# A delta-rule solve spread over four output quarters, and a scan accumulation that begins with the first state instead of the skip term

## The edit

In the solve each head pair h // 2 gets its own quarter of the PSUM partitions for a given block row (`place`), so consecutive matmuls of a block row write four different quarters. The right side multiplies by all 128 rows of `XT` (zero off the diagonal blocks) to reach those quarters. The copy of a block row into `U` becomes four instructions of one head pair each; for the last 9 items VectorE does two of them. On ScalarE the copy of block row 1 moves ahead of the roots. The identity matmul that added the residual and the matmul that added `b2` leave TensorE; two small VectorE additions take their place. The load of the last group's problems no longer stands behind the store of the last inverses but one. In the scans `y_ps` begins with the first state's product, the skip term is added at states 5 and 9, and `finish` works on halves.

```diff
+        def place(i, r):
+            g = (i + r) % NB
+            return slice(BLK * g, BLK * (g + 1))
+        def shared(j):
+            return j >= ITEMS + 2 - LAG
...
-                stores_after.update({GROUP * g + 6: g for g in range(1, ITEMS // GROUP - 1)})
+                stores_after.update({GROUP * g + 6: g for g in range(1, ITEMS // GROUP - 2)})
...
-                store_inverses(ITEMS // GROUP - 1)
+                for g in (ITEMS // GROUP - 2, ITEMS // GROUP - 1):
+                    store_inverses(g)
...
-                def rows_of_u(i):
-                    nc.scalar.activation(U[BLK * i:BLK * (i + 1), :, :], RU8[BLK * i:BLK * (i + 1)], ACT.Copy).then_inc(s["u_done"], 1)
+                def rows_of_u(i, j):
+                    for r in range(HH // 2 if shared(j) else HH):
+                        last = nc.scalar.activation(U[BLK * i:BLK * (i + 1), 2 * r:2 * r + 2, :], RU8[place(i, r), 2 * r:2 * r + 2, :], ACT.Copy)
+                    last.then_inc(s["u_done"], 1)
...
                 for t in TURNS:
+                    if front(b):
+                        act.wait_ge(s["u_mm"], 3 * b + 1)
+                        rows_of_u(1, b)
                     if feeds(e) or again(f + 2):
                         pair_roots(t, pairs_until(t))
...
+                def rows_of_u(i, j):          # on VectorE
+                    for r in range(HH // 2, HH):
+                        last = nc.vector.tensor_copy(U[BLK * i:BLK * (i + 1), 2 * r:2 * r + 2, :], RU8[place(i, r), 2 * r:2 * r + 2, :])
+                    last.then_inc(s["u_shared"], 1)
...
+                        nc.vector.tensor_tensor(m.res[:, e, :], m.res[:, e, :], w["b2"][:, :], ALU.add).then_inc(s["b2_done"], 1)
...
+                        nc.vector.tensor_tensor(m.h[:, e, :], m.h[:, e, :], m.res[:, e, :], ALU.add).then_inc(s["kept"], 1)
...
-                            last = nc.tensor.matmul(RU8[rows, h, :], XT[rows, j % SLOTS, h, rows], vb[rows, j % LAG, h, :], start=(h == 0),
+                            last = nc.tensor.matmul(RU8[place(i, h // 2), h, :], XT[:, j % SLOTS, h, rows], vb[:, j % LAG, h, :], start=(h == 0),
                                                     stop=False, skip_group_check=True)
...
-                    for h in range(H):
-                        last = nc.tensor.matmul(RU8[BLK * i:BLK * (i + 1), h, :], nBT[0:BLK * i, h, BLK * (i - 1):BLK * i], U[0:BLK * i, h, :],
+                    for q in range(2):
+                        for r in range(HH):
+                            h = 2 * r + q
+                            last = nc.tensor.matmul(RU8[place(i, r), h, :], nBT[0:BLK * i, h, BLK * (i - 1):BLK * i], U[0:BLK * i, h, :],
...
-                    if j >= BATCH:
-                        nc.tensor.matmul(out_ps, m.ident, m.res[:, j - BATCH, :], start=True, stop=False)
...
-                    nc.tensor.matmul(down_ps, m.ones_row[0:1, 0:P], w["b2"][:, :], start=True, stop=False)
...
+    SKIP_AT = (5, 9)
...
                     if n == 2 and c > 0:
-                        finish(c - 1)
+                        finish(c - 1, 1)
...
+                        if f == 0 and n == 1 and c > 0:
+                            finish(c - 1, 0)
...
                 def accumulate(k, f):
                     c, cols, n = turn(k)
                     if f == 0:
-                        if n == 0:
-                            skip_path(c)
                         pe.wait_ge(s["hc_done"], k + 1)
-                    last = nc.tensor.matmul(y_ps[:, f, :], m.ident, hc[:, k % 2, f, :], start=False, stop=(n == NSTATE - 1), skip_group_check=True)
+                    if n == 0 and c > 0:
+                        pe.wait_ge(s["y_done"], HALVES * (c - 1) + f + 1)
+                    last = nc.tensor.matmul(y_ps[:, f, :], m.ident, hc[:, k % 2, f, :], start=(n == 0), stop=(n == NSTATE - 1), skip_group_check=True)
...
+                    if n == SKIP_AT[f]:
+                        skip_path(c, f)
```

More of the change, by code:

```diff
@@ L674, in delta_rule_stage @@
                             "blocks_out blocks_in multiplied subtracted selected inv_done inv_out xt_in0 xt_in1 xt_in2 xt_in3 "
-                            "bt_mm bt_done r_mm u_done u_mm o_mm o_done out_mm out_done "
-                            "xf_done tf_mm tf_done up_mm up_done down_mm ffn_done")
+                            "bt_mm bt_done r_mm u_done u_shared u_mm o_mm o_done out_mm out_done "
+                            "b2_done kept xf_done tf_mm tf_done up_mm up_done down_mm ffn_done")
     xt_in = [s["xt_in%d" % k] for k in range(SLOTS)]
@@ L726, in again, with shared_until @@
             return BATCH <= j < ITEMS
+        def shared(j):
+            return j >= ITEMS + 2 - LAG
+        def shared_until(i, j):
+            return NB * (j - (ITEMS + 2 - LAG)) + i + 1
         def pairs_until(t):
@@ L842, in _ @@
                     if front(b):
-                        for i in (1, 2):
-                            act.wait_ge(s["u_mm"], 3 * b + i)
-                            rows_of_u(i)
+                        act.wait_ge(s["u_mm"], 3 * b + 2)
+                        rows_of_u(2, b)
                     if front(f - 1):
@@ L854, in _ @@
                         act.wait_ge(s["u_mm"], 3 * b + 3)
-                        rows_of_u(3)
+                        rows_of_u(3, b)
                     if front(f):
@@ L885, in _ @@
                             act.wait_ge(s["o_mm"], n)
-                        rows_of_u(0)
+                        rows_of_u(0, n)
             @block.vector
@@ L940, in _ @@
                 for t in TURNS:
-                    f, b, e = t, t - LAG, t - LAG - 1
+                    f, b, n, e = t, t - LAG, t - LAG + 1, t - LAG - 1
+                    if front(b) and shared(b):
+                        for i in range(1, NB):
+                            dve.wait_ge(s["u_mm"], 3 * b + i)
+                            rows_of_u(i, b)
+                    if front(n) and shared(n):
+                        dve.wait_ge(s["r_mm"], n + 1)
+                        dve.wait_ge(s["o_mm"], n)
+                        rows_of_u(0, n)
                     if front(f - 1):
@@ L962, in _ @@
                                                 ALU.subtract, ALU.mult).then_inc(s["xf_done"], 1)
+                        dve.wait_ge(s["xf_done"], e + 1)
+                        nc.vector.tensor_tensor(m.res[:, e, :], m.res[:, e, :], w["b2"][:, :], ALU.add).then_inc(s["b2_done"], 1)
                     if front(f):
@@ L997, in _ @@
                         dve.wait_ge(s["out_mm"], b + 1)
+                        if b >= BATCH:
+                            dve.wait_ge(s["kept"], b - BATCH + 1)
                         to = m.res if b < BATCH else m.h
@@ L1001, in _ @@
                         dve.wait_ge(s["down_mm"], e + 1)
+                        dve.wait_ge(s["b2_done"], e + 1)
                         nc.vector.tensor_tensor(m.res[:, e, :], down_ps, m.res[:, e, :], ALU.add).then_inc(s["ffn_done"], 1)
+                        dve.wait_ge(s["ffn_done"], e + 1)
+                        nc.vector.tensor_tensor(m.h[:, e, :], m.h[:, e, :], m.res[:, e, :], ALU.add).then_inc(s["kept"], 1)
                 dve.wait_ge(s["out_done"], ITEMS)
@@ L1067, in block_row @@
                     pe.wait_ge(s["u_done"], NB * j + i)
+                    if shared(j):
+                        pe.wait_ge(s["u_shared"], shared_until(i - 1, j))
                     if i == 1:
                         pe.wait_ge(s["bt_done"], 2 * j + 2)
-                    for h in range(H):
-                        last = nc.tensor.matmul(RU8[BLK * i:BLK * (i + 1), h, :], nBT[0:BLK * i, h, BLK * (i - 1):BLK * i], U[0:BLK * i, h, :],
-                                                start=False, stop=(i == NB - 1 and h == H - 1), skip_group_check=True)
+                    for q in range(2):
+                        for r in range(HH):
+                            h = 2 * r + q
+                            last = nc.tensor.matmul(RU8[place(i, r), h, :], nBT[0:BLK * i, h, BLK * (i - 1):BLK * i], U[0:BLK * i, h, :],
+                                                    start=False, stop=(i == NB - 1 and h == H - 1), skip_group_check=True)
                     last.then_inc(s["u_mm"], 1)
@@ L1076, in read_out @@
                     pe.wait_ge(s["u_done"], NB * j + NB)
+                    if shared(j):
+                        pe.wait_ge(s["u_shared"], shared_until(NB - 1, j))
                     for h in range(H):
@@ L1085, in output @@
                         pe.wait_ge(s["out_done"], j)
-                    if j >= BATCH:
-                        nc.tensor.matmul(out_ps, m.ident, m.res[:, j - BATCH, :], start=True, stop=False)
                     for h in range(HH):
-                        last = nc.tensor.matmul(out_ps, OT[:, h, :], w["out"][j // BATCH][:, h, :], start=(h == 0 and j < BATCH), stop=(h == HH - 1))
```

(43 more changed lines are left out.)

## What the kernel has to compute

```python
def delta_rule(q, k, v, beta):            # 8 heads of 64, 16 sequences of 128 steps, two layers
    def step(W, inp):
        qt, kt, vt, bt = inp
        wk = jnp.einsum('bhde,bhe->bhd', W, kt)
        v_new = bt * (vt - wk)
        W = W + jnp.einsum('bhd,bhe->bhde', v_new, kt)
        return (W, jnp.einsum('bhde,bhe->bhd', W, qt))
...
def step(h, inp):                         # the scan: 256 channels, 16 states
    dt_t, B_t, C_t, u_t = inp
    h = jnp.exp(dt_t[..., None] * A) * h + (dt_t * u_t)[..., None] * B_t[:, None, :]
    return (h, jnp.einsum('bcn,bn->bc', h, C_t))
...
y = ys.transpose(1, 0, 2) + u * Dp        # u * Dp is the skip term
y = y * _silu(z)
```

## The kernel as it stood

| what | us |
|---|---|
| time, median of 3 runs (lowest to highest) | 2398.32 (2391.72 to 2401.63) |
| the profiled execution: its time, its span | 2404.5, 2402.8 |
| busy in the span: PE, DVE, ACT, POOL | 1909.1, 1449.5, 1037.7, 1120.3 |
| `block_row`, all 1536 matmul instructions, first and last start | 304.5 to 781.1 |
| PE busy in 450 to 500 us (granted clock 1.00) | 49.67 of 50 |
| PE busy in 700 to 750 us (granted clock 0.88) | 37.59 of 50 |
| PE idle for the inverses' load (`fw_XT`), 660 to 790 us | 7.0 |
| DVE idle before the LSTM's hidden state (L1722) in all, 12 times | 30.9 |

### Its profile

One profiled execution on the slowest core, in us unless ns is written; L12 is line 12 of the kernel. 1 busy time (PEld: TensorE's weight loads), 2 busy tenths in 40 slices (PEclk: granted clock), 3 DMA queues, 4 the chain that ended last, 5 costly groups with the idle time before them and its releaser, 6 DMA issues. The chain is left out here.

```text
span 2402.8 us, 39406 instructions
## 1 busy us (share of the span) xinstructions
PE 1909.1 (79%) x14058; PEld 1253.9 (52%) x14058; DVE 1449.5 (60%) x2678; ACT 1037.7 (43%) x2420; POOL 1120.3 (47%) x1094
## 2 busy tenths in 40 slices
PE   6996799999987567947657777599986799974991
PEld 4554577778776347934212224266652466642550
DVE  3657866655600401223789896699968799954552
ACT  1662244444433403412756565555547455551110
POOL 3100735554461040041169991399961699934005
PEclk9997899999998557968779998599998799986995
DMA  7000211111110006810022220122210222201662
GB/s 286 1 1 11 46 28 31 36 23 37 37 31 19 9 33 179 225 52 25 2 60 85 75 70 2 30 77 76 73 39 2 64 72 75 72 16 48 196 184 66
DMA packets 196265, 149.77 MB, mean 62 GB/s; under 512 B 93363, under 2 KB 155403, under 8 KB 194554
## 3 DMA queue, kind: packets, MB, share of 16 engines
q1 hardware_dynamic: 191482, 138.61, 20.3%
q0 software_dynamic: 4608, 8.86, 1.2%
HBM read 108.80 MB, written 39.19 MB: 62 GB/s over the span
## 5 line engine op out<-in xcount | busy, mean ns | idle before, releaser
L1628 POOL TENSOR_TENSOR mc_hc<-mc_states,mc_c_sb 128x1024 f32<-128x1024 f32 x192 | 451.4, 2351 | 62.6 <-DVE mc_states L1718 53.8
L1718 DVE TENSOR_TENSOR_SCAN mc_states<-psum,mc_dbu 128x512 f32<-128x512 f32 x384 | 459.3, 1216 | 13.8 <-ACT psum L1639 6.4
L1756 PE MATMUL psum<-mc_hc,ident 128*128 128x512 f32 x768 | 412.4, 634 | 51.7 <-POOL mc_hc L1628 51.7
L1639 ACT ACTIVATE psum<-dt,a 128x508 f32<-128x508 f32 x384 | 261.3, 686 | 19.4 <-DVE mc_states L1718 18.5
L787 POOL TENSOR_TENSOR fw_tmp<-zeros 128x30 f32<-128x30 f32 (+14 forms) x240 | 120.0, 500 | 252.0 <-DMA zeros<-fw_blocks 233.8
L1618 POOL TENSOR_TENSOR mc_dbu<-dtu,mc_b_sb 128x384 f32<-128x384 f32 x192 | 191.2, 997 | 13.6 <-ACT mc_b_sb L1646 13.6
L1756 PEld LDWEIGHTS psum<-mc_hc,ident 128*128 128x128 f32 x768 | 123.9, 193 | 117.9 <-POOL mc_hc L1628 73.4
L1704 DVE TENSOR_TENSOR mc_dbu<-psum,dtu 128x640 f32<-128x640 f32 x192 | 153.6, 800 | 7.3 <-PE psum L1733 7.0
L791 POOL TENSOR_TENSOR zeros<-zeros,fw_tmp 128x30 f32<-128x30 f32 (+14 forms) x240 | 135.6, 565 | 18.8
L1646 ACT ACTIVATE mc_b_sb<-psum 128x192 f32<-128x192 f32 x192 | 63.3, 330 | 167.6 <-PE psum L1739 167.0
L824 ACT ACTIVATE fw_U<-psum 32x512 f32<-32x512 f32 x128 | 75.2, 588 | 135.1 <-PE psum L1071 79.6
(11 more groups left out here) (441 smaller groups left out, 4162.8 us busy)
## 6 DMA issues: line engine op xcount, KB each, us to landing
mc_c_sb<-c_rows SPq DMA_DIRECT2D x192, 256.0 KB, 3.2
e_w<-in_L_ffn_ew SPq DMA_DIRECT2D x64, 256.0 KB, 3.2
slots_x<-zeros SPq DMA_DIRECT2D x12, 1024.0 KB, 12.7
e_x<-slots_x SPq DMA_DIRECT2D x96, 128.0 KB, 2.3
slots_y<-e_y SPq DMA_DIRECT2D x96, 128.0 KB, 2.0
e_w<-in_L_ffn_w SPq DMA_DIRECT2D x64, 128.0 KB, 2.3
fw_blocks<-fw_A SPq DMA_DIRECT2D x128, 32.0 KB, 1.7
zeros<-fw_blocks SPq DMA_DIRECT2D x8, 512.0 KB, 3.7
```

The costliest lines, as they stand in the source:

```text
L1628: nc.gpsimd.tensor_tensor(hc[:, k % 2], states[:, k % 2], c_sb[:, k % AHEAD, :].unsqueeze(1).to_broadcast([P, HALVES, GT]), ALU.mult).then ...
L1639: nc.scalar.activation(decay4[:, f, :, 1:P], z["dt"][:, f, cols].rearrange("p (b t) -> p b t", b=GS)[:, :, 1:P], ACT.Exp, scale=z["a"][:, ...
L1718: nc.vector.tensor_tensor_scan(out=states[:, k % 2, f, :], data0=decay_ps[:, f, :], data1=dbu[:, k % 2, f, :], initial=0.0, op0=ALU.mult, ...
L1756: last = nc.tensor.matmul(y_ps[:, f, :], m.ident, hc[:, k % 2, f, :], start=False, stop=(n == NSTATE - 1), skip_group_check=True)
```

## Measured

The kernel now needs 2.8% less time.

The changed kernel took 2331.43 us (median of 10 runs) beside 2401.86 us for the kernel before in the same session: ratio 0.9724, 95% interval 0.9691 to 0.9757, faster. Its profiled execution took 2332.05 us with a span of 2330.3 us, 72.5 us less than the span of before. Some executions were longer at a lower mean granted clock (2381.44 us here at 0.855 beside 0.877, and two of four in each of two experiments, for which the times of the other two are given); the ratios leave these out.

The account below looks back on a forecast made before the run. TensorE was taken to bound the delta rule while fronts run, a chain of block row and copy its last turns. Turns with a front 38, last turns 28, scans 9: 75 us off 2398, so 2323 us, range 2286 to 2362.

Parts of the forecast that it names:

- output quarters that work side by side: Delta rule: a block row's 16 instructions fall from 1.0 to about 0.3 us once quarters alternate, 2.1 us less per turn.
- The strongest way to the other side: Solve: 128-row matmuls do not overlap across quarters, right side grows from 1.0 to about 4 us in 32 turns; about 2480 us.
- Turns with a front: Delta rule turns while fronts run, TensorE bound: about 1.8 us less in each of 21 turns, 38 us.
- the bias matmul that left TensorE: Turns with a front: the bias or identity matmul leaving TensorE saves 0.2 to 0.4 us more.
- Four copies for one: ScalarE: four copies cost about 1.14 us where one took 0.59; some 0.6 us show as waits before block rows 1 and 3.
- The last turns: Delta rule's end, 10.06 us turns chaining block row and copy: 2.3 us less for 9 shared items, 28 us with the load.
- the wait for the inverses: Last turns: the earlier load of the last problems removes the 7.0 us of waiting for inverses.
- Scans: Scan layers: about 22 us of waits go, up to 13 us of LSTM delays come, net 9 us.
- The six waits of VectorE for the LSTM at a change of chunk: Scans: six waits like the 3.78 us one of VectorE for the LSTM go, about 22 us.
- The price of a skip matmul inside an LSTM turn: Scans: skip matmuls, about 0.85 us a half, delay an LSTM step twice in each of 8 chunks, up to 13 us.

## Afterwards

### Why the prediction was right, and which of its terms were not

The forecast was 2323 us with a range of 2286 to 2362, faster with a chance of 0.92; measured were 2331.43 us. Its sum named 75 us in three terms, the spans of the two traces differ by 72.5. The three terms together measured 35.8 + 20.5 + 13.3 = 69.6 us; the 2.9 us that bring the total nearer lie in stretches that the change leaves alone, and that is luck, as is the way in which the errors of the last turns (7.5 us too many) and of the scans (4 too few) cancel.

**The main cause: output quarters that work side by side.** The forecast took it from the kernel before alone: 64 instructions spread over four PSUM quarters took as long as 16 into one, so a block row of 16 should fall from 1.0 to 0.3 us if its head pairs alternate. In the changed kernel it takes 0.42 us for 1.08 (0.36 to the next matmul, for 1.0). Undoing the rotation alone, in a kernel that is otherwise the changed one without shared copies, brought the block row back to 1.08 us and 38 us of time (2378.3 against 2339.4 and 2341.6 us). That is shown, not argued. The Trainium skill, "TensorEngine Tiling (Array Packing)", Key Properties, says that different tiles can load weights and multiply in parallel; the trace agrees, for tiles of 32, 64, 96 and 128 rows, all by 32 columns: a block row's weight loads take 0.27 us for 0.92, its matmuls 0.42 for 1.08.

**The strongest way to the other side did not come.** It was that matmuls over all 128 rows would not overlap across quarters, so that the right side of the solve, 64 matmul instructions, would grow from 1.0 to 4 us. It takes 1.10 us for 1.09.

**Turns with a front: 38 us forecast, 35.8 measured.** These are the turns in which the projections and scores of a later item share TensorE with the solve. One fell from 17.49 to 15.58 us, 1.9 us for a forecast 1.8. Three kernels between before and after show the way: the quarters alone, with four copies for one, give 0.50 us (16.99); the copy of block row 1 put ahead of ScalarE's roots, which wait for VectorE, 0.99 us more (16.00); and the bias matmul that left TensorE, 0.2 to 0.4 us in the forecast, the last 0.42 us. All but the rotation gave 0.59 us (16.90). So the number was right while its account was incomplete: the forecast credited the quarters with 2.1 us less 0.6 of waits for the longer copies, 1.5 us net, and 1.49 came, but it did not say that two thirds of them hung on the early copy. With the quarters alone the whole kernel took 2389.25 us, 10 us less than before; with the early copy added 2374.45 us.

**Four copies for one: right by accident.** The forecast priced them at 1.14 us after four other small activations; they took 1.11 us. But four copies whose input and output lie in the same quarter took 0.75 us in the kernel whose rotation was undone, so the price is not that of four instructions alone. The rotated copies differ in two things, that most of them end in another quarter than they begin in and that each reads another quarter than the one before it; no run separates these.

**The last turns: 28 us forecast, 20.5 measured; this is the term that was mis-sized most.** The last 11 turns have no front, and in 9 of them VectorE makes two of the four copies. Four things are short. The forecast took 10.06 us for every one of these turns, but only four of the eleven were so short before, and they took 130.58 us in all. Such a turn takes 8.12 us at full clock, 1.94 us less than 10.06, where 2.3 was forecast: TensorE begins block rows 2 and 3 some 0.14 us after VectorE's half of the copy ends, where it began 0.05 us after ScalarE's copy, so the two give 0.53 and 0.55 us instead of 0.7. The clock stayed under its full level: over these turns its mean is 0.87 for 0.89 before, and most turns take about 9.2 us. And the wait for the inverses fell from 7.0 to 2.3 us, not to zero. Of the 7.5 us that are missing, the shorter gain per turn makes 3.2 (9 x 0.36) and the wait 2.3; the rest, by the turns' lengths, is the clock. The mechanism is right: with ScalarE alone making the copies these turns took 125.46 us instead of 110.06, a part of it through the clock (0.82).

**Scans: 9 us forecast, 13.3 measured, by terms that partly cancel.** The six waits of VectorE for the LSTM at a change of chunk were put at 22 us; by the turns' lengths they gave 3 x 3.93 us in layer 1 and 3 x 4.11 us in layer 2, 24 us. What the forecast did not see is that some 1.5 us of each was a low clock: the four skip matmuls behind TensorE's wait took 3.3 to 3.6 us at a mean granted clock of 0.53 to 0.58, for 1.98 us at full clock, and with the wait gone the clock no longer falls there. The price of a skip matmul inside an LSTM turn was put at up to 13 us in all; at two places per chunk the turns grew by 0.86 us, 13.7 us in eight chunks. Left out was layer 0, which has no LSTM: there too VectorE had waited at a change of chunk, 1.77 us at the first and 3.47 us at the second, for matmuls that stand behind the skip matmuls, and the layer took 8.6 us less (6.6 beside the changed kernel with the old scans). Left out on the other side was the clock at the start of a layer: layer 2 began with 33 us at 1.2 GHz instead of 15 us, which ate its gain (232.61 us for 231.61). Putting only the first chunk's skip matmuls back ahead of the first state brought that layer to 223.48 us and the whole kernel to 2318.42 us, 13 us under the changed kernel. Putting the whole old scan stage back cost 9 us (2340.21 us).

Open: why layer 1, with the same order of matmuls as layer 2, had its full clock back 15 us after its start in the changed kernel; with the rotation undone and ScalarE alone copying both layers took 26 us for it. No run separates that. Nor was the removal of the residual's identity matmul tried by itself.

### What to carry to other kernels

Small matmuls that write one 32-partition quarter one after the other took 1.08 us here where the same ones over four quarters took 0.42: look for a group whose time per instruction is several times that of a neighbouring group, and rotate the quarters. Then follow whoever reads the result, since the gain is only as large as the consumer's place in its own queue allows: here moving one copy ahead of a wait gave 0.99 us a turn, twice what the rotation gave without it (0.50). When a change moves dense matmuls out of the start of a stage, compare the granted clock of that start in both traces. And where an engine waits inside a stage, look at the clock behind the wait: here a wait of 1.54 us was followed by matmuls that took some 1.5 us longer at the low clock.

### What the runs showed of the hardware

- Copies from PSUM whose source quarter changes from one to the next, and that mostly end in another quarter than they begin in, follow each other more slowly on ScalarE: four of 32x128 took 1.11 us (268 ns each), and 0.75 us (258 ns each) where all read and write one quarter. One of them alone hardly differs, the spacing does: (1.11 - 0.27) / 3 = 0.28 us against (0.75 - 0.26) / 3 = 0.16 us. The Trainium skill, "ScalarE: Activation LUTs", What ACT_TABLE_LOAD costs, states an overlap of about 93 ns between activations that follow each other; the traces agree where the quarter stays the same (0.26 - 0.16 = 0.10 us) and show none where it rotates.
- ScalarE and VectorE read one PSUM bank at the same moment, in different quarters, in 0.55 and 0.59 us for two copies each. ScalarE's copies take 268 ns each there, the same as where it copies alone.
- In the LSTM layers of the kernel before the granted clock fell to 0.50 at every change of chunk, where TensorE had waited 1.54 us, and the four matmuls of 128x512 behind the wait took 3.3 to 3.6 us instead of 1.98.
- The same LSTM turn takes 3.32 us at the full clock of TensorE and up to 6.28 us at half of it, though VectorE, nearly full at 3.32 us (11.94 of 12 us), works at an unchanged rate (a scan takes 1.22 us in both). At the lower clock TensorE is busy for all of the 12 us and VectorE for 6.66: TensorE then sets the turn.
